# A fused attention and expert kernel: first loads moved ahead, corners without transposition, maxima turned a step later

## The chip, the cores and the metric

The kernel runs on one core of one Trainium2 chip. The metric is device time of one execution in microseconds (us); before the change it is 2748.67 us, the median of three runs (2747.48 to 2751.28).

## The reference

Input is x of shape (2, 2048, 256). One layer of attention with 16 heads of 16 channels is followed by a layer norm, then a dense mixture of two experts out of eight, chosen once per batch entry, and two more layer norms. Cut to what the change touches, with pos = arange(2048):

```python
q, k, v = proj(Wq, bq), proj(Wk, bk), proj(Wv, bv)        # (B, 16, S, 16)
idx  = clip(pos[None, :] - pos[:, None], -20, 20) + 20
attn = softmax((q @ k^T + einsum('bhqd,qkd->bhqk', q, rel_k[idx])) / 4)
x    = attn @ v + einsum('bhqk,qkd->bhqd', attn, rel_v[idx])
out  = x @ Wo.T + bo
```

Outside a band of 20 positions around the diagonal the relative term is one of two constants per query, which is folded into two versions of the keys. Inside the band it differs for each pair and has to be added.

## The kernel before, in words

Four blocks follow each other, each with its own engine programs and semaphores: `setup` (small tables), `project`, `attention`, `experts`.

`project` runs over 8 chunks of 512 tokens. First all four weights are turned by PE (L274), and DVE copies them out of PSUM (L357) after it has added up the biases (L345 to L353). Per chunk PE turns the input (L284), multiplies with the weights (L293, L300), ACT adds biases (L318, L323), and ACT, DVE and POOL split queries and keys into three bf16 parts. SP stores them to DRAM: 20 stores for a chunk (L229, L233), and the load of a later chunk's input (L216) stands between them on SP's queue. ACT's first act is a wait for the bias sums (L307).

`attention` runs over 8 groups (4 heads of one batch entry), each with 4 chunks of 512 queries (qc 0 to 3), each with 16 steps of 128 keys, in the order of the table ORDER. PE does in every step the second products of two pairs of heads (`second`, transposed scores, L835 to L844), on which ACT takes the exponential (L954), and the values of the step before (`values`, L863). The softmax needs each row's maximum ahead of that. So between these parts PE works through a stream of jobs for the next chunk: "m" scores for maxima (L817), reduced by DVE (L1089, and L1094 where the band crosses, the window), "d" row products of queries with the band's table (L756), copied and sent to DRAM by ACT (L932 to L938), and "r", the turning of the maxima (L780). Behind a chunk's last "m" (CLOSING) DVE reduces the maxima and splits them into three bf16 parts in five small operations (`split_rows`, L1132 to L1136); "r" transposes these, DVE copies them (L1098), and SP writes them as three more rows of the queries (L636), which the next chunk's first step waits for. Jobs go through a ring of three PSUM banks: PE waits until DVE has taken the job three before. The function `plan` deals the jobs out to the 16 steps (so many a step, by the counts of the PLAN_ lines L581 to L586), and `places_of` says behind how many jobs of a step the two pairs and the values stand.

The band's rows come back from DRAM, skewed, as `near` (L653, L655), and the two 32x32 corners that reach into neighbouring tiles as `side` (L660, L662), three copies of each. DVE transposes `side` into `corner` (L1069) at the first window job of a chunk (NEXT), POOL splits this into bf16 parts `cparts` in four operations behind step 11 (`split_corners`, L998 to L1009), and PE adds them with the help of `pick`, a shifted identity as weights (L844).

At the start of `attention` SP loads queries, keys and values of group 0 (L612, L620, L627, 48 issues and 4 more), then the near and side rows, once ACT has written the seven row products of chunk 0.

Of the kernel before, what the change touches and what calls it, by code (L numbers as in the profile page):

```python
# [166 lines left out]

def project(nc, t, x, wq, bq, wk, bk, wv, bv, wo, rel_k, rel_v):


    with ExitStack() as ctx:
# [39 lines left out]
        def _(sp):  # L211
# [28 lines left out]
            load(1)  # L240
            with nc.allow_non_contiguous_dma("small biases"):
# [8 lines left out]
                sp.dma_start(rrow[:, 1, :], rel_v[NREL - 1, :].partition_broadcast(P)).then_inc(s_b, 16)  # L250
            sp.wait_ge(s_zero, 1)
# [6 lines left out]
            for n in range(1, B * NC):  # L258
                if n + 1 < B * NC:
                    load(n + 1)  # L260
                store(n - 1)
            store(B * NC - 1)
# [80 lines left out]
        def _(dve):  # L343
            chain = Count(s_bias_chain)
            dve.wait_ge(s_b, B_LOADS)  # L345
# [8 lines left out]
            for i in range(4):  # L354
                dve.wait_ge(s_wt, i + 1)
                dst = wt[:, i, :, :] if i < 3 else t["wot"][:, :, :]
                dve.tensor_copy(dst, ps[:, i, :].rearrange("p (k o) -> p k o", k=KE)).then_inc(s_wtc, 1)  # L357
# [81 lines left out]
def attention(nc, t):  # L439
# [7 lines left out]
    with ExitStack() as ctx:  # L447
        sb = lambda n, s, d: ctx.enter_context(nc.sbuf_tensor(n, s, d))
        sem = lambda n: ctx.enter_context(nc.semaphore(n))
        qs = sb("qs", [KR + PARTS, QC, HG, CH], BF16)  # L450
        ks = sb("ks", [KR + PARTS, 2, HG, S], BF16)
# [3 lines left out]
        corner = sb("corner", [HP * PARTS, 2, HG * TPC, HP], F32)  # L455
        cparts = sb("cparts", [HP * PARTS, 2, 2, HG * TPC, HP], BF16)
        pick = sb("pick", [HP * PARTS, 2, P], BF16)
# [16 lines left out]
        (s_q, s_q1, s_k, s_v, s_qmid, s_kmid, s_qlast, s_kend, s_knear, s_krest, s_vnear, s_vrest, s_ones, s_job, s_taken, s_mc, s_mready,  # L474
         s_row, s_st, s_exp, s_pv, s_pw, s_oc, s_rcp, s_out, s_pwz, s_seen, s_copied, s_less, s_held,
         s_turned, s_summed) = [sem(n) for n in (
             "q_loaded", "q_next_loaded", "k_loaded", "v_loaded", "q_mid_loaded", "k_mid_loaded", "q_last_loaded", "k_end_loaded", "k_near_loaded", "k_rest_loaded",
# [6 lines left out]
        s_side, s_corner, s_split, s_pick = sem("side_loaded"), sem("corner_turned"), sem("corner_split"), sem("pick_ready")  # L484
# [82 lines left out]
        def plan(counts, *runs):  # L567
# [10 lines left out]
            assert not jobs, jobs  # L578
            return steps

        PLAN_B = plan([4, 4, 5, 5, 6], (0, AT_B + K1, JB[K1:]), (0, AT_C, JC[:EARLY]))  # L581
# [4 lines left out]
        PLAN_A = plan([4] * 8 + [5], (1, AT_A + AHEAD, JA[AHEAD:]), (1, AT_B, JB[:K1]))  # L586
# [20 lines left out]
        def _(sp):  # L607
            def load_q(go, a, e, s):
                for r, part in enumerate(Q_PART):
# [136 lines left out]
        def _(pe):  # L746
# [122 lines left out]
            def places_of(mine):  # L869

                kinds = [job[0] for _, _, job in mine]
                if "r" not in kinds:
                    return (1, 2, 4)
# [880 lines left out]
```

## Time and profile before

| | |
|---|---|
| median of 3 runs | 2748.67 us (2747.48 to 2751.28) |
| profiled execution | 2752.43 us, its span 2750.5 us |
| busy over the span | PE 88%, DVE 68%, ACT 48%, POOL 25% |
| mean granted clock of TensorE | 0.947 of full speed |

How to read it: a span is the time from the first to the last instruction of one profiled execution. PE is TensorE's matmuls, PEld its weight loads, DVE VectorE, ACT ScalarE, POOL GpSimd, SPq and ACTq the DMA issues of SyncE and ScalarE. A busy share is an average over stages that have different limits, so the windows by stage are to be read beside it. In the timeline a row has start, duration, engine, line, operation, output and input, the count of merged instructions, and in brackets the idle time before it with what ended it.

### The profile page before, as it was taken

How to read it: one execution, taken by the hardware profiler on the slowest of the kernel's cores; microseconds unless marked ns; L12 is line 12 of the kernel's file. 1: busy time of each engine (PE TensorE's matmuls, PEld its weight loads, DVE VectorE, ACT ScalarE, POOL GpSimd, SP SyncE). 2: the span in 40 equal slices, each digit the busy share in tenths (PEclk: the TensorE clock that was granted, in tenths of full speed). 3: DMA queues.
4: the chain of work that ended last, by engine and by line, in shares of the span. 5: the costliest groups of instructions: out<-in, count | busy, mean ns of one | idle time of the engine just before them, and what ended most of it. 6: DMA issues, size and time to landing. Idle time of an engine off the chain costs nothing. (4 is left out here: it accounts for less than half of the span.)

```text
span 2750.5 us, 45013 instructions
## 1 busy us (share of the span) xinstructions
PE 2414.1 (88%) x16280; PEld 1131.1 (41%) x16280; DVE 1863.2 (68%) x4905; ACT 1316.1 (48%) x1541; POOL 687.7 (25%) x1025
## 2 busy tenths in 40 slices
PE   4837999999899999999999999899999669989998
PEld 2511333433433343343334334333433446656656
DVE  3947887887788888878788877888886243332223
ACT  2511655455456645555564565565456313332222
POOL 1551323232223323222231322223133120000000
PEclk9955999999999999999999999999999879999999
DMA  4983233434423342442334235333422330001000
GB/s 161 283 235 88 64 70 81 85 70 96 96 68 71 83 85 56 106 101 66 69 86 83 56 90 105 77 72 86 82 51 48 76 107 16 8 24 61 8 8 16
DMA packets 459095, 219.64 MB, mean 80 GB/s; under 512 B 246902, under 2 KB 448122, under 8 KB 458874
## 3 DMA queue, kind: packets, MB, share of 16 engines
q1 hardware_dynamic: 367514, 175.71, 27.6%
q10 hardware_dynamic: 91360, 41.05, 5.6%
q8 instruction: 130, 2.13, 0.3%
q14 instruction: 91, 0.75, 0.1%
HBM read 133.22 MB, written 83.02 MB: 79 GB/s over the span
## 5 line engine op out<-in xcount | busy, mean ns | idle before, releaser
L1089 DVE TENSOR_REDUCE mx<-sc_ps 128x1 f32<-128x512 f32 (+5 forms) x2368 | 1255.6, 569 | 302.4 <-PE sc_ps L817 286.2
L954 ACT ACTIVATE pr<-st_ps 128x1024 f32<-128x1024 f32 x1024 | 999.4, 1022 | 781.1 <-PE st_ps L837 512.6
L817 PE MATMUL sc_ps<-ks,qs 96*128 96x512 bf16 (+3 forms) x2432 | 733.4, 364 | 105.9 <-DVE mx L1094 31.1
L837 PE MATMUL st_ps<-qs,ks 99*128 99x512 bf16 (+3 forms) x2304 | 623.4, 353 | 9.1 <-DMA qs<-mt 4.5
L863 PE MATMUL o_ps<-pr,vs 128*32 128x512 f32 (+4 forms) x5120 | 558.4, 527 | 0.5 <-ACT pr L954 0.5
L1029 POOL COPY pw<-pr 32x128 f32<-32x128 f32 (+3 forms) x752 | 230.0, 306 | 1142.9 <-ACT pr L954 1043.0
L817 PEld LDWEIGHTS sc_ps<-ks,qs 96*128 96x128 bf16 x2432 | 199.3, 98 | 623.1 <-DVE mx L1089 258.0
L837 PEld LDWEIGHTS st_ps<-qs,ks 99*128 99x128 bf16 x2304 | 216.0, 100 | 211.6 <-ACT pr L954 82.4
L1478 PE MATMUL hp_ps<-x1t,w1s 128*128 128x512 f32 x512 | 233.2, 609 | 20.7 <-ACT hid L1554 16.5
L1554 ACT ACTIVATE hid<-hp_ps,b1s 128x512 f32<-128x512 f32 x128 | 86.1, 686 | 275.1 <-PE hp_ps L1478 274.9
L1675 DVE SCALAR_TENSOR_TENSOR y<-op_ps,wb,y 128x256 f32<-128x256 f32 x60 | 24.9, 478 | 279.6 <-PE op_ps L1492 279.6
L1492 PE MATMUL op_ps<-w2s,hid 128*128 128x256 f32 x960 | 212.3, 382 | 0.0
L1094 DVE CUSTOM_DVE_ANT_0 near<-sc_ps,near 128x160 f32<-128x160 f32 (+1 forms) x704 | 203.6, 289 | 0.0
L1492 PEld LDWEIGHTS op_ps<-w2s,hid 128*128 128x128 f32 x960 | 184.2, 192 | 32.4 <-issue 7.6
L863 PEld LDWEIGHTS o_ps<-pr,vs 128*32 128x32 f32 x5120 | 110.0, 109 | 188.0 <-issue 131.5
L932 ACT ACTIVATE band_rows<-sc_ps 128x332 f32<-128x332 f32 (+1 forms) x215 | 110.1, 512 | 127.6 <-PE sc_ps L756 113.8
L1018 POOL TENSOR_TENSOR near<-near,mneg 128x2048 f32<-128x2048 f32 x32 | 115.4, 3607 | 205.6 <-PE sc_ps L791 180.1
L1478 PEld LDWEIGHTS hp_ps<-x1t,w1s 128*128 128x128 f32 x512 | 97.5, 194 | 142.7 <-issue 109.0
L835 PE MATMUL st_ps<-ident,near 128*128 128x128 f32 x512 | 141.3, 276 | 1.9 <-ACT pr L954 1.2
L756 PE MATMUL sc_ps<-line,qs 96*128 96x166 bf16 x528 | 75.5, 242 | 43.2 <-DMA qs<-q_parts 30.3
L1396 POOL TENSOR_TENSOR xbeta<-x,rows 128x256 f32<-128x256 f32 x32 | 27.2, 890 | 318.5 <-DVE z L1591 318.5
L844 PEld LDWEIGHTS st_ps<-cparts,pick 96*128 96x128 bf16 x960 | 72.8, 97 | 35.8 <-issue 1.3
(154 smaller groups left out, 1697.6 us busy)
## 6 DMA issues: line engine op xcount, KB each, us to landing
near<-skewed_rows SPq DMA_DIRECT2D x32, 1280.0 KB, 7.4
skewed_rows<-band_rows ACTq DMA_DIRECT2D x98, 220.5 KB, 3.1
skewed_rows<-band_rows ACTq DMA_DIRECT2D x117, 147.0 KB, 2.1
k_parts<-parts SPq DMA_DIRECT2D x64, 192.0 KB, 3.4
qs<-q_parts SPq DMA_DIRECT2D x192, 64.0 KB, 2.8
ks<-k_parts SPq DMA_DIRECT2D x144, 64.0 KB, 2.4
ks<-k_parts SPq DMA_DIRECT2D x48, 192.0 KB, 6.1
v_ones<-vst SPq DMA_DIRECT2D x64, 136.0 KB, 2.3
```

Of the source, the lines that this page charges most:

```text
L817: mm = pe.matmul(bank[:, a - lo:e - lo], qs[0:KR, qc, h, q0:q0 + P], ks[0:KR, kind, h, a:e], start=(i == 0), stop=True, skip_group_check=True)
L835: mm = pe.transpose(st[:, h, place:place + P], near[:, qc % 2, row + kt, HP:HP + P], ident[:, :])
L837: mm = pe.matmul(st[:, h, a - CH * qc:e - CH * qc], ks[:, kind, h, P * kt:P * kt + P], qs[:, qc, h, a - CH * qc:e - CH * qc], start=(i == ...
L863: mm = pe.matmul(ops[HP * h:HP * h + HP, a - CH * qc:e - CH * qc], vs[:, kind, place:place + HP], pr[:, n % PRB, h, a - CH * qc:e - CH * q ...
L932: act.activation(band_rows[:, i, 0:n, :].rearrange("p n w -> p (n w)"), sc[:, at % RING, 0:RW * n], ACT.Copy).then_inc(s_copied, 1)
L954: act.activation(pr[:, n % PRB, 2 * pair:2 * pair + 2, :], st[:, 2 * pair:2 * pair + 2, :], ACT.Exp).then_inc(s_exp, 1)
L1018: pool.tensor_tensor(own, own, mneg[:, :].unsqueeze(2).to_broadcast([P, HG * TPC, P]), ALU.add).then_inc(s_less, 1)
L1029: pool.tensor_copy(pw[a:e, :, lo:lo + m], pr[a:e, n % PRB, :, lo - CH * qc:lo - CH * qc + m]).then_inc(s_pw, 1)
L1089: ins = dve.tensor_reduce(mx[:, row, place:place + 1], bank[:, a:e], AX.X, ALU.max)
L1094: ins = dve.tensor_tensor_reduce(part, bank[:, a:e], part, 1.0, LOWEST, ALU.add, ALU.max, mx[:, row, place:place + 1])
L1478: mm = pe.matmul(hp[:, f % 2, :], w1s[:, k, kk, P * f:P * f + P], x1t[:, b, kk, CH * c:CH * (c + 1)], start=(kk == 0), stop=(kk == KE - 1))
L1492: mm = pe.matmul(op[:, k, i // 2, E * (i % 2):E * (i % 2) + E], hid[:, m % 2, f, P * i:P * i + P], w2s[:, k, f, :], start=(f == 0), stop=( ...
```

## The change

Four edits, in the order of the diff. (1) `load_queries` and `load_keys` take the place of SP's two helpers; the tiles `qs` and `ks` and four semaphores are made ahead of `project`, which issues 24 of group 0's loads itself: 6 after the stores of chunk 4, 12 after those of chunk 5, 6 after those of chunk 6. (2) In `project` DVE copies the weights ahead of the bias sums, and load(1) stands behind the bias loads. (3) `corner` and its transposition are gone: POOL splits `side` itself, into a `cparts` padded with zeros, and PE's corner product takes `cparts` as weights (cut so that the corner stands at one end) and `pick`, a plain identity of 32 columns, as the moving side, which transposes. The reload of `side` waits for POOL's split in place of the transposition. (4) `plan` puts "r" and all jobs behind it off to the next step and spreads them over three steps, and `places_of` puts both pairs of that step ahead of "r"; counts of two plans rise so that the closing job comes a step earlier. In `attention` the first loads are in a new order, near and side rows ahead of most.

```diff
             mm.then_inc(s_turn, 1)
 
 
+def load_queries(sp, t, group, a, e, s):
+
+    for r, part in enumerate(Q_PART):
+        sp.dma_start(t["qs"][HD * r:HD * r + HD, a:e, :, :].rearrange("d c h t -> d (c h) t"),
+                     t["qp"][group, part, a:e].rearrange("c (h d) t -> d (c h) t", d=HD)).then_inc(s, 16)
+
+
+def load_keys(sp, t, group, kind, a, e, s):
+
+    for r, part in enumerate(K_PART):
+        sp.dma_start(t["ks"][HD * r:HD * r + HD, kind, :, a:e],
+                     t["kp"][group, kind, part][:, a:e].rearrange("(h d) t -> d h t", d=HD)).then_inc(s, 16)
+
+
 def project(nc, t, x, wq, bq, wk, bk, wv, bv, wo, rel_k, rel_v):
...
             load(0)
-            load(1)
             with nc.allow_non_contiguous_dma("small biases"):
...
                 sp.dma_start(rrow[:, 1, :], rel_v[NREL - 1, :].partition_broadcast(P)).then_inc(s_b, 16)
+            load(1)
             sp.wait_ge(s_zero, 1)
...
                 store(n - 1)
+                if n == NC + 1:
+                    for i in range(2):
+                        sp.wait_ge(s_st[i], stored(NC - 2 + i))
+                    load_queries(sp, t, 0, 0, 1, t["s_q"])
+                elif n == NC + 2:
+                    load_keys(sp, t, 0, 1, 0, 2 * CH, t["s_k"])
+                    load_queries(sp, t, 0, 1, 2, t["s_q1"])
+            load_keys(sp, t, 0, 1, 2 * CH, (QC - 1) * CH, t["s_kmid"])
             store(B * NC - 1)
...
             chain = Count(s_bias_chain)
+            for i in range(4):
+                dve.wait_ge(s_wt, i + 1)
+                dst = wt[:, i, :, :] if i < 3 else t["wot"][:, :, :]
+                dve.tensor_copy(dst, ps[:, i, :].rearrange("p (k o) -> p k o", k=KE)).then_inc(s_wtc, 1)
+
             dve.wait_ge(s_b, B_LOADS)
...
             dve.wait_ge(s_bias, 1)
-            for i in range(4):
-                dve.wait_ge(s_wt, i + 1)
-                dst = wt[:, i, :, :] if i < 3 else t["wot"][:, :, :]
-                dve.tensor_copy(dst, ps[:, i, :].rearrange("p (k o) -> p k o", k=KE)).then_inc(s_wtc, 1)
 
...
         sem = lambda n: ctx.enter_context(nc.semaphore(n))
-        qs = sb("qs", [KR + PARTS, QC, HG, CH], BF16)
-        ks = sb("ks", [KR + PARTS, 2, HG, S], BF16)
+        qs, ks = t["qs"], t["ks"]
+        s_q, s_q1, s_k, s_kmid = t["s_q"], t["s_q1"], t["s_k"], t["s_kmid"]
         vs = sb("vs", [P, 2, QT * HG * VW + 2 * (HP - VW)], F32)
         near = sb("near", [P, 2, HG * TPC, WIN], F32)
         side = sb("side", [HP * PARTS, 2, HG * TPC, HP], F32)
-        corner = sb("corner", [HP * PARTS, 2, HG * TPC, HP], F32)
-        cparts = sb("cparts", [HP * PARTS, 2, 2, HG * TPC, HP], BF16)
-        pick = sb("pick", [HP * PARTS, 2, P], BF16)
+        cparts = sb("cparts", [HP * PARTS, 2, HG * TPC, P + HP], BF16)
+        pick = sb("pick", [HP * PARTS, HP], BF16)
         band_rows = sb("band_rows", [P, 2, 3, RW], F32)
...
                     k = len(jobs) - 1
                 steps.append([jobs.pop(0) for _ in range(min(k, len(jobs)))])
             assert not jobs, jobs
+            turned = [i for i, mine in enumerate(steps) if any(job[0] == "r" for _, _, job in mine)]
+            if turned:
+
+                i = turned[0]
+                k = [job[0] for _, _, job in steps[i]].index("r")
+                left = steps[i][k:] + [one for mine in steps[i + 1:] for one in mine]
+                steps[i] = steps[i][:k]
+                each = -(-len(left) // min(QT - 1 - i, 3))
+                for j in range(i + 1, QT):
+                    steps[j], left = left[:each], left[each:]
+                assert not left
             return steps
 
-        PLAN_B = plan([4, 4, 5, 5, 6], (0, AT_B + K1, JB[K1:]), (0, AT_C, JC[:EARLY]))
+        PLAN_B = plan([5, 5, 5, 6], (0, AT_B + K1, JB[K1:]), (0, AT_C, JC[:EARLY]))
         PLAN_B0 = plan([6], (0, AT_B + len(JWT), JB0), (0, AT_C, JC[:EARLY]))
         PLAN_C1 = plan([4, 5, 5], (0, AT_C + EARLY, JC[EARLY:LATE]))
         PLAN_C2 = plan([5], (0, AT_C + LATE, JC[LATE:]), (1, AT_A, JA[:AHEAD]))
         PLAN_C2_END = plan([5], (0, AT_C + LATE, JC[LATE:]))
-        PLAN_A = plan([4] * 8 + [5], (1, AT_A + AHEAD, JA[AHEAD:]), (1, AT_B, JB[:K1]))
+        PLAN_A = plan([4] * 3 + [5], (1, AT_A + AHEAD, JA[AHEAD:]), (1, AT_B, JB[:K1]))
         NONE = [[] for _ in range(QT)]
 
         V_CUT = (TPC, NT)
...
             def load_q(go, a, e, s):
-                for r, part in enumerate(Q_PART):
-                    src = (t["qp"][go[1], part] if isinstance(go[0], int) else
-                           t["qp"][bass.ds(go[0] + go[1], 1), part].rearrange("o c r t -> (o c) r t"))
-                    sp.dma_start(qs[HD * r:HD * r + HD, a:e, :, :].rearrange("d c h t -> d (c h) t"),
-                                 src[a:e].rearrange("c (h d) t -> d (c h) t", d=HD)
-                                 ).then_inc(s, 16)
+                load_queries(sp, t, sum(go), a, e, s)
 
             def load_k(go, kind, a, e, s):
-                for r, part in enumerate(K_PART):
-                    src = (t["kp"][go[1], kind, part] if isinstance(go[0], int) else
-                           t["kp"][bass.ds(go[0] + go[1], 1), kind, part].rearrange("o c t -> (o c) t"))
-                    sp.dma_start(ks[HD * r:HD * r + HD, kind, :, a:e], src[:, a:e].rearrange("(h d) t -> d h t", d=HD)
-                                 ).then_inc(s, 16)
+                load_keys(sp, t, sum(go), kind, a, e, s)
 
...
 
-            load_q((0, 0), 0, 1, s_q)
-            load_ahead((0, 0), None)
-            load_first((0, 0), None)
-            load_rest((0, 0), None)
-            load_near((0, 0), 0, None)
-            load_near((0, 0), 1, None)
+            first = (0, 0)
+            load_k(first, 0, 0, CH, s_knear)
+            load_k(first, 1, P * NT, S, s_kend)
+            load_near(first, 0, None)
+            load_q(first, 2, LQ, s_qmid)
+            load_v(first, 1, 0, P * NT, s_v)
+            load_v(first, 1, P * NT, S, s_vnear)
+            load_v(first, 0, 0, CH, s_vnear)
+            load_rest(first, None)
+            load_near(first, 1, None)
             sp.wait_ge(s_taken, NR0 + len(JA))
...
                         for h in (2 * pair, 2 * pair + 1):
-                            mm = pe.matmul(st[:, h, place:place + HP], pick[:, edge, :],
-                                           cparts[:, qc % 2, edge, TPC * h + qt - TPC * qc, :],
+                            first = HP * (1 - edge)
+                            mm = pe.matmul(st[:, h, place:place + HP],
+                                           cparts[:, qc % 2, TPC * h + qt - TPC * qc, first:first + P], pick[:, :],
                                            start=False, stop=True, skip_group_check=True)
...
 
-                kinds = [job[0] for _, _, job in mine]
-                if "r" not in kinds:
-                    return (1, 2, 4)
-                end = kinds.index("r")
-                begin = max([k + 1 for k, (_, _, job) in enumerate(mine) if job in CLOSING and k < end], default=min(1, end))
-                return (begin, max(begin, end - 1), end)
+                if mine and mine[0][2][0] == "r":
+                    return (0, 0, 1)
+                end = [k + 1 for k, (_, _, job) in enumerate(mine) if job in CLOSING]
+                return (end[0], end[0] + 1, end[0] + 2) if end and end[0] < 4 else (1, 2, 4)
 
...
                     pool.memset(vs[:, kind, place:place + HP - VW], 0.0).then_inc(s_ones, 1)
                     pool.wait_ge(s_ones, 2 + 2 * kind + (first > 0))
                     pool.sem_inc(s_seen, 1)
-            pool.memset(pick[:, :, :], 0.0).then_inc(s_pick, 1)
+            pool.memset(cparts[:, :, :, :], 0.0).then_inc(s_pick, 1)
             pool.wait_ge(s_pick, 1)
             pool.sem_inc(s_seen, 1)
             for j in range(PARTS):
-                for edge, place in ((0, P - HP), (1, 0)):
-                    rows = slice(HP * j, HP * j + HP)
-                    pool.tensor_copy(pick[rows, edge, place:place + HP], t["identb"][rows, rows]).then_inc(s_pick, 1)
-                    pool.wait_ge(s_pick, 2 * j + edge + 2)
-                    pool.sem_inc(s_seen, 1)
+                rows = slice(HP * j, HP * j + HP)
+                pool.tensor_copy(pick[rows, :], t["identb"][rows, rows]).then_inc(s_pick, 1)
+                pool.wait_ge(s_pick, j + 2)
+                pool.sem_inc(s_seen, 1)
             pool.sem_inc(s_pw, 1)
 
             def split_corners(go, qc):
 
                 done = [val(go, 4 * QC, 4 * qc + i + 1) for i in range(4)]
-                parts = cparts[:, qc % 2, :, :, :]
-                pool.wait_ge(s_corner, val(go, QC, qc + 1))
+                parts = cparts[:, qc % 2, :, :].rearrange("p x (n k) -> p n x k", k=HP)[:, 4::-4, :, :]
+                pool.wait_ge(s_side, val(go, SIDES * QC, SIDES * (qc + 1)))
                 pool.sem_inc(s_seen, 1)
-                pool.tensor_copy(parts, corner[:, :, :, :]).then_inc(s_split, 1)
+                pool.tensor_copy(parts, side[:, :, :, :]).then_inc(s_split, 1)
                 pool.wait_ge(s_split, done[0])
                 pool.sem_inc(s_seen, 1)
-                pool.tensor_tensor(corner[0:2 * HP, :, :, :], corner[0:2 * HP, :, :, :], parts[0:2 * HP], ALU.subtract
+                pool.tensor_tensor(side[0:2 * HP, :, :, :], side[0:2 * HP, :, :, :], parts[0:2 * HP], ALU.subtract
                                    ).then_inc(s_split, 1)
                 pool.wait_ge(s_split, done[1])
                 pool.sem_inc(s_seen, 1)
-                pool.tensor_copy(parts[0:2 * HP], corner[0:2 * HP, :, :, :]).then_inc(s_split, 1)
+                pool.tensor_copy(parts[0:2 * HP], side[0:2 * HP, :, :, :]).then_inc(s_split, 1)
                 pool.wait_ge(s_split, done[2])
                 pool.sem_inc(s_seen, 1)
                 rows = slice(HP, 2 * HP)
-                pool.tensor_tensor(parts[rows], corner[rows, :, :, :], parts[rows], ALU.subtract).then_inc(s_split, 1)
+                pool.tensor_tensor(parts[rows], side[rows, :, :, :], parts[rows], ALU.subtract).then_inc(s_split, 1)
                 pool.wait_ge(s_split, done[3])
                 pool.sem_inc(s_seen, 1)
...
                     if job == NEXT[qc]:
-                        turn_corners(go, qc)
                         dve.wait_ge(s_near[qc % 2], val(go, 16 * QC, 32 * (qc // 2 + 1)))
...
         setup(nc, t, rel_k, rel_v)
-        project(nc, t, hidden, wq, bq, wk, bk, wv, bv, wo, rel_k, rel_v)
-        attention(nc, t)
+        with ExitStack() as inner:
+            t["qs"] = inner.enter_context(nc.sbuf_tensor("qs", [KR + PARTS, QC, HG, CH], BF16))
+            t["ks"] = inner.enter_context(nc.sbuf_tensor("ks", [KR + PARTS, 2, HG, S], BF16))
+            for name, signal in (("s_q", "q_loaded"), ("s_q1", "q_next_loaded"), ("s_k", "k_loaded"), ("s_kmid", "k_mid_loaded")):
+                t[name] = inner.enter_context(nc.semaphore(signal))
+            project(nc, t, hidden, wq, bq, wk, bk, wv, bv, wo, rel_k, rel_v)
+            attention(nc, t)
         experts(nc, t, hidden, bo, w1, b1, w2, b2, wr, br, gamma, beta, out)
```

## Rows read from the trace of the kernel before

**Rows 1.** Windows: start:end, length; PE, PEld, DVE, ACT, POOL busy; PEclk, DMA, GB/s.

```profile
38.90:174.60 135.70, 96.81 (x320) 56.97 (x320) 100.25 (x121) 60.11 (x81) 65.70 (x25) 0.90 0.80 251
174.60:252.90 78.30, 42.92 (x111) 10.09 (x111) 43.75 (x123) 6.64 (x13) 32.51 (x18) 0.50 0.68 157
252.90:2115.40 1862.50, 1710.56 (x13436) 697.28 (x13437) 1519.62 (x4046) 1054.29 (x1190) 524.83 (x883) 0.97 0.36 78
```

**Rows 2.** Waits of PE, long part: us, times, longest.

```profile
PE sc_ps L780 <- DVE mparts L1136: 50.7, 31, 2.7
PE sc_ps L817 <- DVE mx L1089: 27.4, 115, 0.4
```

**Rows 3.** Timeline, start of the projections.

```profile
33.66 2.82 DVE L351 TENSOR_TENSOR vbias<-vrow,rrow 128x16 f32<-128x16 f32 x32
...
40.26 1.28 ACT L313 ACT_TABLE_LOAD   x1 [40.26 <-PE proj_ps L284]
...
42.20 8.70 PE L293 MATMUL proj_ps<-xt,wt 128*128 128x512 f32 x16 [1.18 <-ACT xt L313]
```

**Rows 4.** Timeline of SP's queue, last store of the projections and loads.

```profile
167.64 4.50 SPq L233 DMA_DIRECT2D v_ones<-vst  x8
...
185.80 2.80 SPq L612 DMA_DIRECT2D qs<-q_parts  x6
```

**Rows 5.** Timeline, start-up of attention, ACT and DVE.

```profile
179.83 0.59 ACT L932 ACTIVATE band_rows<-sc_ps 128x498 f32<-128x498 f32 x1 [29.36 <-PE sc_ps L756]
...
197.28 0.45 ACT L932 ACTIVATE band_rows<-sc_ps 128x332 f32<-128x332 f32 x1 [1.42 <-DMA side_rows<-band_rows]
...
198.43 17.51 DVE L1089 TENSOR_REDUCE mx<-sc_ps 128x1 f32<-128x512 f32 x28 [38.90 <-PE sc_ps L817]
220.93 1.24 DVE L1069 STREAM_TRANSPOSE corner<-side 96x1024 f32<-96x1024 f32 x1 [4.99 <-DMA side<-skewed_rows]
```

**Rows 6.** DMA issues, with KB each and median us to landing.

```profile
side_rows<-band_rows ACTq DMA_DIRECT2D x117, 4.8 KB, 2.1
```

**Rows 7.** Timeline of PE, the turning of the maxima in four chunks.

```profile
794.60 0.33 PE L780 MATMUL sc_ps<-identb,mparts 128*16 128x128 bf16 x3 [1.97 <-DVE mparts L1136]
...
850.74 0.33 PE L780 MATMUL sc_ps<-identb,mparts 128*16 128x128 bf16 x3 [1.51 <-DVE mparts L1136]
...
906.48 0.33 PE L780 MATMUL sc_ps<-identb,mparts 128*16 128x128 bf16 x3 [2.66 <-DVE mparts L1136]
...
963.48 0.33 PE L780 MATMUL sc_ps<-identb,mparts 128*16 128x128 bf16 x3 [0.76 <-DVE mparts L1136]
```

**Rows 8.** Timeline of PE, last steps of a chunk without jobs.

```profile
856.93 1.04 PE L837 MATMUL st_ps<-qs,ks 99*128 99x512 bf16 x4
...
857.89 1.06 PE L863 MATMUL o_ps<-pr,vs 128*32 128x512 f32 x8
...
858.89 1.28 PE L837 MATMUL st_ps<-qs,ks 99*128 99x512 bf16 x4
```

**Rows 9.** Timeline of POOL and DVE at two turnings.

```profile
792.09 2.12 POOL L1009 TENSOR_TENSOR cparts<-corner,cparts 32x1024 bf16<-32x1024 f32 x1 [0.18 <-POOL cparts L1005]
...
792.19 2.05 DVE L1135 CAST mparts<-mrest 128x16 bf16<-128x16 f32 x1
...
850.53 2.12 POOL L1009 TENSOR_TENSOR cparts<-corner,cparts 32x1024 bf16<-32x1024 f32 x1 [0.18 <-POOL cparts L1005]
```

**Rows 10.** The corners: window of L1069 alone, timeline, page's group of L844.

```profile
252.90:2115.40 1862.50, 38.32 (x31) 0.97 0.36 78
...
937.69 0.38 PE L817 MATMUL sc_ps<-ks,qs 96*128 96x512 bf16 x1 [1.02 <-DVE mx L1094]
...
L844 PEld LDWEIGHTS st_ps<-cparts,pick 96*128 96x128 bf16 x960 | 72.8, 97 | 35.8 <-issue 1.3
```

**Rows 11.** Windows from the third turning to the fourth, two groups.

```profile
661.84:723.17 61.33, 55.62 (x383) 20.76 (x384) 45.95 (x124) 36.09 (x40) 18.88 (x29) 0.94 0.38 91
906.48:963.48 57.00, 52.59 (x384) 20.16 (x385) 45.67 (x124) 35.98 (x40) 18.87 (x29) 1.00 0.41 98
```

More of the change, by code:

```diff
@@ L473, in attention @@
         ops = ctx.enter_context(nc.psum_tensor("o_ps", [P, CH], F32))
-        (s_q, s_q1, s_k, s_v, s_qmid, s_kmid, s_qlast, s_kend, s_knear, s_krest, s_vnear, s_vrest, s_ones, s_job, s_taken, s_mc, s_mready,
+        (s_v, s_qmid, s_qlast, s_kend, s_knear, s_krest, s_vnear, s_vrest, s_ones, s_job, s_taken, s_mc, s_mready,
          s_row, s_st, s_exp, s_pv, s_pw, s_oc, s_rcp, s_out, s_pwz, s_seen, s_copied, s_less, s_held,
          s_turned, s_summed) = [sem(n) for n in (
-             "q_loaded", "q_next_loaded", "k_loaded", "v_loaded", "q_mid_loaded", "k_mid_loaded", "q_last_loaded", "k_end_loaded", "k_near_loaded", "k_rest_loaded",
+             "v_loaded", "q_mid_loaded", "q_last_loaded", "k_end_loaded", "k_near_loaded", "k_rest_loaded",
              "v_near_loaded", "v_rest_loaded", "ones_ready", "job_done", "job_taken", "max_chain", "max_split",
@@ L483, in attention @@
         s_near = [sem(f"near_loaded{i}") for i in range(2)]
-        s_side, s_corner, s_split, s_pick = sem("side_loaded"), sem("corner_turned"), sem("corner_split"), sem("pick_ready")
+        s_side, s_split, s_pick = sem("side_loaded"), sem("corner_split"), sem("pick_ready")
         SIDES = 16 * 2 * PARTS
@@ L657, in load_near @@
                 if last or qc:
-                    hold(s_corner, val(go, QC, qc))
+                    hold(s_split, val(go, 4 * QC, 4 * qc))
                 for j in range(PARTS):
@@ L905, in _ @@
             pe.wait_ge(s_ones, 5)
-            pe.wait_ge(s_pick, 1 + 2 * PARTS)
+            pe.wait_ge(s_pick, 1 + PARTS)
             chunk((0, 0), 0, PLAN_B0)
@@ L1063, in link @@
                 dve.wait_ge(s_mc, val(go, 4 * QC, number))
-            def turn_corners(go, qc):
-                dve.wait_ge(s_side, val(go, SIDES * QC, SIDES * (qc + 1)))
-                wait(dve, s_split, val(go, 4 * QC, 4 * qc))
-                dve.transpose(corner[:, :, :, :].rearrange("p e x q -> p (e x q)"),
-                              side[:, :, :, :].rearrange("p e x k -> p (e x k)")).then_inc(s_corner, 1)
             def take(go, job, at):
```

## The prediction

> **What bounds the kernel now.** I read the windows by stage first, then PE's waits, then the timeline where stages meet. Three stages have three limits [rows 1]. In the projections (38.9 to 174.6) PE is busy 97 of 136 us while DMA stands at 0.80; SP's queue issues almost without a break up to 167.64 + 4.50 = 172.1 [rows 4], and that is the bound. The first 78 us of attention are a start-up in which the engines work one after another: PE 43 us busy, DVE 44, granted clock 0.50. The long part, 1862 us, has PE busy 1711 and DVE 1520: PE sets the pace, and where it stops it stops for DVE. The largest such stop is the one before the transposition of the split maxima (L780, "turning" below): 50.7 us in 31 waits; the waits for a free bank of the ring are short, 27.4 us in 115 of the largest kind [rows 2]. The expert stage isn't touched and keeps its time.
>
> **Part 1, the start of the projections.** DVE's bias sums end at 33.66 + 2.82 = 36.5; the weights are copied behind them, PE waits for these, and the first product of chunk 0 starts at 42.2 [rows 3]. With the weights copied first PE can turn chunk 0 some 9 us earlier, but ACT still waits for the bias sums ahead of its first copy, and that is late next. load(1) behind the bias loads brings them forward by its issue, 0.5 us: sums done at 36.0, table load 1.28, copy 0.6, product at 38.0. Gain 4.2 us. load(1) is wanted at chunk 1 only, some 14 us after chunk 0, which hides its delay.
>
> **Part 2, 24 loads inside the projections.** They go onto the queue that bounds this stage, 6 + 12 + 6 issues at 2.80/6 = 0.47 us [rows 4], 11.3 us, and every store behind them moves by that. load(7) has only the first six ahead of it (2.8 us), so PE is late by no more, and its results for chunk 7 lie ready before SP comes to them. End of the block: 174.6 - 4.2 + 11.3 = 181.7. If the DMA engines' bytes set the pace and not the issues, it is some 4 us less.
>
> **Part 3, start-up of attention.** DVE began its first maxima at 198.43, 23.8 us after the block began: about 5 us for the queries, then seven copies of row products by ACT from 179.83 to 197.73, each of which waits for the landing of the rows written two copies earlier, up to 4 us, while SP's 48 loads share the DMA engines [rows 5]. Now the queries lie ready, and SP issues only 12 loads before it has to wait for these very rows. With a landing of 2.1 us [rows 6] a pair of copies takes 2.1 + 0.45 + 0.9 = 3.5 us, the seven some 11 in place of 17.9; DVE starts at 181.7 + 12.7 = 194.4, 4.0 us earlier. If the landings stay slow it starts 2.5 later. Its 28 reductions (17.5 us) follow. Then it stood 5.0 us for the side rows and spent 1.24 on the transposition; now the near and side rows are second on SP's queue, with some 16 us to land, and both go: 6.2 us. POOL's setup grows by the larger clearing, which has tens of us until the first chunk. Start-up in all -10.2 us (bounds +1 and -15).
>
> **Part 4, the maxima turned a step later, and jobs spread.** After a chunk's closing job PE runs two pairs of second products and the values of a step and then waits for DVE's chain of five small operations: 1.97, 1.51, 2.66 and 0.76 us in the four chunks of a group [rows 7], the same in every group. The change puts one more step's two pairs ahead of the turning, 857.89 - 856.93 = 0.96 us [rows 8]. Three waits of four shrink by 0.96 and the fourth goes: 22 x 0.96 + 7 x 0.76 + 0.36 (the first, shorter one) = 27 of the 50.7 us. The maxima's rows then have two steps with jobs ahead of the next chunk, so nothing new is late, except in the last group, where no jobs fill them: +1. Behind the turning, jobs packed into one step wait for the ring, 0.2 us at a time, some five times a group; over three steps that goes, 1.2 x 7.75 groups = 9 us. Earlier jobs in PLAN_A and PLAN_B only move work that PE has anyway; I cost them at nothing, and if five window jobs a step make PE wait for DVE it is about 1 us a group, which stays in the range.
>
> What is left of the wait is seen in the chain. One of its casts takes 2.05 us and ends at 794.24, within 0.03 of the end of POOL's operation at 792.09 + 2.12 [rows 9]; where POOL is quiet the wait is the 0.76 one.
> The Trainium skill's page "SBUF — State Buffer", section "SBUF: two separate sides", says that DVE and GpSimd share a port pair as an exclusive lock held for a whole instruction, and that row agrees. By this rule the waits can't go wholly while POOL splits the corners at step 11, as it still does. Were the casts free of POOL, all 50.7 us would go and the sum be 24 us larger.
>
> **Part 5, corners without transposition.** 31 transpositions, 38.3 us, leave DVE in the long part. PE gets between 0 (where it paces) and all 38. Beside one of them it waits 1.02 us for the ring [rows 10], beside the others of that group between 0.2 and 1.05: I take 0.8 for each, 25 us. POOL's split waits for side rows that land before their transposition was due. One wait is new: SP's reload of `side`, with the next group's query and key loads queued behind it, is held until POOL has split the corners before. The split ends at 852.65 [rows 9], and the reload is issued only once the next chunk has begun (858.89), so the wait finds it done; a split 6 us longer would uncover it. PE's corner products keep their number and their 97 ns weight loads, of which there was one for each already [rows 10]; I cost the swapped operands at nothing.
>
> **Part 6, the clock.** After some of the long waits the granted clock falls to its half for some us: from the third turning to the fourth it takes 61.33 us at a mean of 0.94 and 57.00 at 1.00 [rows 11]. The long part's mean is 0.97 [rows 1], so some 110 us run at half and at most 55 are lost. Less is lost where DVE paces. After the change the waits are about 1.0, 0.5, 1.7 and 0, and most of these stretches should go: I take 20 us, bounds 0 and 45.
>
> **Sum.** -10.2 - 27 + 1 - 9 - 25 - 20 = -90 us. Against the profiled execution (2752.4, its span 2750.5) this is 2662; the median of the runs is 3.8 lower, so 2659. This case's own range is 2625 to 2695. Less than 0.2%, 5.5 us, couldn't be told from no change.
>
> **Rivals.**
> (a) Handed back: DVE and PE are coupled by three banks, and what PE gains at one place it waits for at the next. For it: DVE is busy 82% of the long part, and behind the turning the ring holds PE at once. Against: steps without jobs, in which DVE is idle, end each chunk [rows 8]. Start-up -10, half of the turning -13, a third of the corners -8, no clock: about -30, 2719. Chance 0.17.
> (b) The waits go wholly and the clock stays up: -14 - 50 - 9 - 38 - 40 = -151, 2598. It needs DVE's chain to come ahead of POOL's operations, and with 1.24 us less before it that may be so in some chunks. A mixture with the forecast lies near 2625. Chance 0.18.
> (c) Slower: POOL's split, which now writes at a pitch of 160 elements, takes much longer. It takes 6.9 us today and ends at 852.65 in the tightest case, 6.2 ahead of the next chunk's first product at 858.89 [rows 8, 9]. Up to 13 us nothing is late; from 6.9 + 6.2 + 90/31 = 16 us on it eats the whole gain. At 17: 31 x 4 - 90 = +34, 2783. Against: the old form already wrote runs of 32 in two halves, and the count of elements is the same. Chance 0.04.
> (d) The start-up gets no shorter: the 24 issues only change places and the rows land as slowly as before. Then -79, 2670, inside the forecast's own range.
> (e) No change within 0.2%, where (a) meets the low bound of each part: 0.03.
>
> The forecast has 0.58. Range 2612 to 2712: it reaches into (b) and nearly to (a). Faster 0.93, same 0.03, slower 0.04.
>
> **What would show it.** The block of the projections ends some 7 us later, DVE's first maxima stand near 194 with no stop before the first window job; the turning waits about 1.0, 0.5, 1.7 and 0, the casts before it still ending with POOL's operations; hardly a stretch at half clock; the long part near 1782 us. It is wrong if the waits only move to the ring (a), if POOL's split outgrows its 6.9 us (c), or if PE waits for chunk 7's input in the projections.

## The result and the profile after

The changed kernel takes 2706.0 us (median of 4 runs, 2703.1 to 2707.9), the kernel before 2748.1 beside it: a ratio of 0.985, 95% interval 0.982 to 0.988. The change is faster, by 42 us (1.5%) where 90 were forecast. The profiled execution took 2706.9 us, its span 2704.8.

The windows by stage of the changed kernel: start and end, length, busy us and instructions of PE, its weight loads, DVE, ACT and POOL, granted clock, DMA share, GB/s. The three rows answer to [rows 1].

```profile
38.90:180.50 141.60, 96.82 (x310) 56.27 (x308) 99.67 (x119) 58.22 (x79) 65.66 (x24) 0.85 0.84 257
180.52:243.80 63.28, 42.89 (x111) 10.11 (x111) 42.52 (x122) 6.64 (x13) 35.97 (x15) 0.50 0.74 163
243.80:2068.60 1824.80, 1690.47 (x13433) 698.18 (x13434) 1491.38 (x4014) 1054.59 (x1190) 524.13 (x882) 0.97 0.36 79
```

The projections end 5.9 us later and the start-up of attention is shorter. Of the long part 38 us went where some 80 were forecast, and its granted clock is 0.97 as before. What PE waits for in it (us in total, times, longest):

```profile
PE sc_ps L845 <- DMA ks<-k_parts: 30.1, 14, 3.5
PE sc_ps L808 <- DVE mparts L1154: 29.8, 22, 2.1
PE sc_ps L845 <- DVE mx L1107: 20.6, 76, 0.4
PE sc_ps L845 <- DVE on L1142: 19.1, 22, 1.1
```

Against [rows 2] the turning waits fell from 50.7 to 29.8 us, by 21 where the forecast took off 27. But the first row is one that was small in the kernel before: PE waits for the landing of keys, 14 times, 30.1 us. The same row of the kernel before:

```profile
PE sc_ps L817 <- DMA ks<-k_parts: 4.8, 6, 1.5
```

Where the time went is seen from the distance between turnings. The turnings are numbered as in [rows 7]; each kind of stretch is summed over all groups of the profiled execution (8, 8, 8 and 7 stretches), in us:

| | start of attention's first turning | 4th to next 1st | 1st to 2nd | 2nd to 3rd | 3rd to 4th | last turning |
|---|---|---|---|---|---|---|
| before | 247.9 | 558.0 | 447.3 | 452.9 | 409.1 | 2115.3 |
| after | 238.9 | 553.3 | 429.0 | 426.8 | 422.1 | 2070.1 |
| difference | -9.1 | -4.7 | -18.3 | -26.1 | **+13.0** | -45.2 |

Three kinds of stretch gained, and the one from the third turning to the fourth got longer. It holds chunk 3, whose steps take their jobs from PLAN_A. Timeline of PE there (start, us, engine and line, operation, in brackets the idle time before it and who ended it):

```profile
904.68 0.38 PE L845 MATMUL sc_ps<-ks,qs 96*128 96x512 bf16 x1
907.62 0.38 PE L845 MATMUL sc_ps<-ks,qs 96*128 96x512 bf16 x1 [2.56 <-DMA ks<-k_parts]
...
924.71 0.38 PE L845 MATMUL sc_ps<-ks,qs 96*128 96x512 bf16 x1 [2.86 <-DMA ks<-k_parts]
```

and two windows of the same kernel, before the first of these two products and behind it:

```profile
904.00:907.60 3.60, 1.06 (x11) 0.73 (x12) 1.66 (x9) 1.85 (x2) 1.04 (x4) 1.00 0.28 60
907.60:911.00 3.40, 3.38 (x16) 1.21 (x17) 1.35 (x6) 0.18 (x1) 0.79 (x3) 0.56 0.00 0
```

SP issues the first six loads of these keys from 901.04 on, behind PE's last products on the old ones. The row with x12 merges two sets of six; the last row, of a narrower window, shows the second set:

```profile
897.12 0.35 SPq L651 DMA_DIRECT2D vs<-v_ones  x1
900.36 0.60 PE L865 MATMUL st_ps<-qs,ks 99*128 99x512 bf16 x2
901.04 21.75 SPq L178 DMA_DIRECT2D ks<-k_parts  x12
...
919.49 3.31 SPq L178 DMA_DIRECT2D ks<-k_parts  x6
```

`ks` has one buffer. SP may load the next group's keys over chunk 0's only once the fifth step of chunk 3 (counted from one, in the order of ORDER) has read them, and over the last ones only behind the ninth: these are the holds with NEAR and END ahead of `load_k`. SP's queue was not late: it stood idle from 897.47 until PE ended the fifth step's products at 900.96. The first product that reads new keys came 6.6 us after SP's first issue, of which the six issues take 2.8 (0.47 each), so it waited; the second came 5.2 us after the first issue of its own six. Behind the first wait PE ran at a granted clock of 0.56, where it had been 1.00. The loads can't come earlier, since the old keys are in use; it is the job that came earlier. With `[4] * 8 + [5]` the first job on the new keys of chunk 0 stood in the seventh step and the first on the last keys in the eleventh; with `[4] * 3 + [5]` they stand in the sixth and the tenth, right behind the steps that release the loads.

### The profile page after: what moved, and what is told of

Read it like the earlier page. It is cut to its first block and busy times, and to the rows that moved or that the text cites. A ratio compares the mean times of both kernels' runs of the same rounds, so it can differ in the third digit from the quotient of the medians.

```text
span 2704.8 us, 44976 instructions
## 1 busy us (share of the span) xinstructions
PE 2396.9 (89%) x16280; PEld 1132.9 (42%) x16280; DVE 1835.0 (68%) x4873; ACT 1317.3 (49%) x1541; POOL 691.4 (26%) x1022
## 5 line engine op out<-in xcount | busy, mean ns | idle before, releaser
L845 PE MATMUL sc_ps<-ks,qs 96*128 96x512 bf16 (+3 forms) x2432 | 724.8, 361 | 101.2 <-DMA ks<-k_parts 30.1
L865 PE MATMUL st_ps<-qs,ks 99*128 99x512 bf16 (+3 forms) x2304 | 612.2, 348 | 9.0 <-DMA qs<-mt 4.6
L892 PE MATMUL o_ps<-pr,vs 128*32 128x512 f32 (+4 forms) x5120 | 567.3, 532 | 0.5 <-ACT pr L981 0.5
L1693 DVE SCALAR_TENSOR_TENSOR y<-op_ps,wb,y 128x256 f32<-128x256 f32 x60 | 24.9, 478 | 280.2 <-PE op_ps L1510 280.2
L1414 POOL TENSOR_TENSOR xbeta<-x,rows 128x256 f32<-128x256 f32 x32 | 27.2, 883 | 318.7 <-DVE z L1609 318.7
L873 PEld LDWEIGHTS st_ps<-pick,cparts 96*128 96x128 bf16 x960 | 73.1, 97 | 36.5 <-issue 2.4
```

The costliest lines, as they stand in the source:

```text
L845: mm = pe.matmul(bank[:, a - lo:e - lo], qs[0:KR, qc, h, q0:q0 + P], ks[0:KR, kind, h, a:e], start=(i == 0), stop=True, skip_group_check=True)
L865: mm = pe.matmul(st[:, h, a - CH * qc:e - CH * qc], ks[:, kind, h, P * kt:P * kt + P], qs[:, qc, h, a - CH * qc:e - CH * qc], start=(i == ...
L892: mm = pe.matmul(ops[HP * h:HP * h + HP, a - CH * qc:e - CH * qc], vs[:, kind, place:place + HP], pr[:, n % PRB, h, a - CH * qc:e - CH * q ...
```

## Experiments

Each was timed beside the kernel before, which took 2749.1 us beside experiments 1 and 2, 2750.8 beside 3 to 6 and 2746.9 beside 7, so times of different experiments compare to some 4 us. "Half clock" below is the time between 275 us and the last turning in which the trace's clock records show the lower of TensorE's two levels: 99 us in 17 stretches before, 85 us in 23 after. Steps in words are counted from one (the fifth step); the code, with its `i == 11`, and the recorded texts count from zero.

**1. Each part by itself.** Three kernels, each the kernel before with one part of the diff: edits 1 and 2 (weights first, 24 loads in the projections, the new order of the first loads), edit 3 (corners), and edit 4 (maxima turned a step later, with both raised counts).

> The kernel before with the first two edits alone: group 0's first 24 loads inside the projections, the new order of the first loads of attention, weights copied ahead of the bias sums. If the start-up is worth what the two traces say (246.7 against 237.7 for the end of chunk 0's maxima, 5 of it the side rows' stall), it is 7 to 10 us faster than before, some 2739. If the gain of the start-up needs the corners' new form, it is under 4.

> The kernel before with the corners' edit alone: POOL splits the side rows, no transposition on DVE. Theory 1 (PE gets most of what leaves DVE where windows are DVE-bound): 15 to 25 us faster, and the turning waits stay 2.0, 1.5, 2.7, 0.8, since the casts end with POOL's operations. Theory 2 (handed back to the ring and to the next wait): under 8 us.

> The kernel before with the new planning alone (maxima turned a step later, counts of PLAN_A and PLAN_B raised). Theory 1 (PLAN_A's earlier jobs run into key loads that SP may not issue yet): the stretches before the first, second and third turning gain 2 to 3 us each, the stretch from the third to the fourth loses 1 to 3, so 15 to 25 us faster in all, with some 30 us of PE waits for the keys' DMA. Theory 2 (no such waits without the other edits, as the keys' loads and the jobs shift together): no DMA waits, 35 to 45 us faster.

| | median us | ratio, 95% interval | against before |
|---|---|---|---|
| start-up alone | 2741.7 | 0.997, 0.996 to 0.998 | -7 |
| corners alone | 2727.2 | 0.992, 0.990 to 0.993 | -22 |
| plan alone | 2730.8 | 0.993, 0.991 to 0.994 | -18 |
| all together | 2706.0 | 0.985, 0.982 to 0.988 | -42 |

They add up to 47, near the 42 of the whole, so hardly anything is lost between the parts. Each gain lies in the first range that was expected for it. Two are about what the forecast gave them (10 and 25), and the third is short of its 27 for the turnings, 9 for the ring and what the clock was to give. PE's waits with the plan alone:

```profile
PE sc_ps L791 <- DVE mparts L1145: 29.7, 22, 2.2
PE sc_ps L828 <- DMA ks<-k_parts: 27.2, 12, 3.5
```

The wait for keys is here without the other edits, with 27.2 us; with the corners alone it is 3.7 us and with the start-up alone 4.8, as before. The corners alone left the turning waits where they were:

```profile
PE sc_ps L779 <- DVE mparts L1127: 50.5, 30, 2.7
```

so their 22 us come from DVE's time and not from the turnings. PE's wait for the ring behind the window reductions is the row that fell, from 23.7 us in the same window of the kernel before to

```profile
PE sc_ps L816 <- DVE mx L1085: 12.3, 48, 1.0
```

**2. The changed kernel with the old counts of PLAN_A.** The counts alone, with the turning a step later and all else kept:

```diff
-        PLAN_A = plan([4] * 3 + [5], ...
+        PLAN_A = plan([4] * 8 + [5], ...
```

> The changed kernel with PLAN_A's counts as before (4 jobs in each of the first eight steps, then 5); all else as changed. Theory 1 (key loads): the 30 us of PE waits for the keys' DMA fall under 6, the stretch from the third to the fourth turning falls from 60 to 54 or 56 us, and the kernel is 25 to 45 us faster than the changed one, 2660 to 2680. Theory 2 (PE would have waited there for DVE anyway): the waits change their name and the time stays within 8 us of the changed kernel's.

2663.3 us (2661.9 to 2668.7), ratio 0.969 (0.968 to 0.971): 43 us faster than the changed kernel, as the first theory expected. Timeline of SP and PE at the same place of the same group; from SP's first issue to the waiting product it is 6.6 us again, but the product is due 5.6 us behind that issue where it was due 4.0 behind it:

```profile
893.25 17.65 SPq L178 DMA_DIRECT2D ks<-k_parts  x12
...
899.89 0.38 PE L845 MATMUL sc_ps<-ks,qs 96*128 96x512 bf16 x1 [1.04 <-DMA ks<-k_parts]
```

The waits for keys are 5.2 us in 6 in place of 30.1 in 14, half clock is 51 us in 14 stretches in place of 85 in 23, and the stretches from the third turning to the fourth sum to 386.4 in place of 422.1. The sizes close: 24.9 us of waits, and 34 us less at half clock, which are worth at most 17, make at most 42; the two profiled executions are 39 us apart and the medians 43.

**3. Counts between the two.** `[4] * 5 + [5]`, which should move one of the two jobs out of its step and leave the other.

> The changed kernel with PLAN_A between the two: 4 jobs in each of five steps, then 5. By the counts the first job on the keys of chunk 0 stands at the start of step 6 (step 5 in the changed kernel, 6 with the old counts), the first on the keys of chunk 3 still in step 9 (step 10 with the old counts), two jobs later in it. Theory 1 (key loads released after steps 4 and 8): the first of the two DMA waits of a group goes, the second stays at 1.5 to 2.5 us; time between the two kernels, 2675 to 2695. Theory 2 (the loads' waits come from SP's queue being late as a whole): both waits shrink alike.

2685.4 us (2680.9 to 2690.0), ratio 0.976 (0.973 to 0.978), half way as expected, but not by the expected detail. Both waits are still there and both are shorter, 23.4 us in 14 in place of 30.1; at the same place of the group, PE's timeline:

```profile
905.64 0.38 PE L845 MATMUL sc_ps<-ks,qs 96*128 96x512 bf16 x1 [1.98 <-DMA ks<-k_parts]
...
919.86 0.38 PE L845 MATMUL sc_ps<-ks,qs 96*128 96x512 bf16 x1 [1.87 <-DMA ks<-k_parts]
```

So a wait isn't there or gone by the number of the step alone: the first job moved only from the end of the sixth step to the start of the seventh, the second two jobs back within the tenth, and each wait lost a part. The other part of the gain is clock, 58 us at half in 14 stretches.

**4. Both old counts.** PLAN_B too goes back, in the kernel of experiment 2:

```diff
-        PLAN_B = plan([5, 5, 5, 6], ...
+        PLAN_B = plan([4, 4, 5, 5, 6], ...
```

> The changed kernel with both plans' counts as before. The stretch from the fourth turning to the next group's first takes 70.5 us with the raised PLAN_B and took 70.3 with corners alone. Theory 1 (PLAN_B's rise only moves work that PE has anyway): within 4 us of the kernel with the old PLAN_A alone (2663). Theory 2 (it costs, as the plan-only kernel's stretch of 72.5 against 71.4 suggests): 6 to 10 us faster than that, 2655.

2653.9 us (2647.4 to 2658.9), ratio 0.965 (0.963 to 0.967), 9 us below experiment 2, as the second theory expected. The raised counts of PLAN_B cost as well, though no load stands behind them. Its turning waits and ring waits:

```profile
PE sc_ps L845 <- DVE mx L1107: 29.3, 110, 0.4
PE sc_ps L808 <- DVE mparts L1154: 20.8, 22, 1.5
```

The turning waits fell from 29.8 to 20.8, by the first turning of each group (2.14 to 0.84), half clock is 10 us in 3 stretches in place of 51 in 14, and the stretches from the first turning to the second sum to 409.5 in place of 430.5. (The two profiled executions are 17 us apart, the medians 9.) The first turning in the changed kernel, in the timeline of DVE, POOL and PE:

```profile
766.74 0.25 DVE L1150 TENSOR_REDUCE mneg<-mx 128x16 f32<-128x96 f32 x1
...
767.19 2.12 POOL L1027 TENSOR_TENSOR side<-side,cparts 64x1024 f32<-64x1024 f32 x1 [0.18 <-POOL cparts L1024]
767.24 2.11 DVE L1152 TENSOR_TENSOR mrest<-mneg,mparts 128x16 f32<-128x16 f32 x1
...
769.48 1.03 POOL L1031 CAST cparts<-side 64x1024 bf16<-64x1024 f32 x1 [0.17 <-POOL side L1027]
769.59 0.95 DVE L1154 TENSOR_TENSOR mparts<-mrest,mparts 128x16 bf16<-128x16 f32 x1
...
770.68 0.27 PE L808 MATMUL sc_ps<-identb,mparts 128*16 128x128 bf16 x2 [2.14 <-DVE mparts L1154]
```

Two operations of 16 elements, begun 0.05 and 0.11 us behind POOL's, end within 0.04 us of them: 2.11 and 0.95 us each. The same two are 0.17 us where POOL is quiet. With both old counts the chain is hardly better off; it is the casts that are long then:

```profile
755.41 0.25 DVE L1150 TENSOR_REDUCE mneg<-mx 128x16 f32<-128x96 f32 x1
755.70 0.74 DVE L1151 CAST mparts<-mneg 128x16 bf16<-128x16 f32 x1
...
756.59 2.12 POOL L1035 TENSOR_TENSOR cparts<-side,cparts 32x1024 bf16<-32x1024 f32 x1 [0.18 <-POOL cparts L1031]
756.69 2.06 DVE L1153 CAST mparts<-mrest 128x16 bf16<-128x16 f32 x1
757.04 1.22 PE L865 MATMUL st_ps<-qs,ks 99*128 99x512 bf16 x4
...
759.11 0.27 PE L808 MATMUL sc_ps<-identb,mparts 128*16 128x128 bf16 x2 [0.85 <-DVE mparts L1154]
```

The chain takes 3.80 us with the raised counts (766.74 to 770.54) and 3.55 with the old ones (755.41 to 758.96), in POOL's split both times. What differs is PE's work beside it: 1.80 us in the one (to 768.54, where the wait begins), 2.85 in the other (to 758.26). PLAN_B's raised counts do not bring the closing job into an earlier step, as PLAN_A's do. It stays in the thirteenth, as the second job in place of the fifth, but the turning then opens the fourteenth step; with the old counts it opens the fifteenth, and the two pairs of one more step (757.04) stand ahead of it. Of the 1.30 us that the wait lost 1.05 are this work of PE and 0.25 the shorter chain. A smaller part is another wait of PE, for `on` (L1142): 19.6 us and at longest 1.1 in experiment 2's kernel, with 6 of its 14 half-clock stretches behind such waits; 16.7 us, at longest 0.8 and no such stretch here.

**5. The split moved away from the chain.** Behind the ninth step in place of the twelfth, in experiment 2's kernel, so that POOL is done before the closing job:

```diff
-                    if i == 11 and following:
+                    if i == 8 and following:
```

> The kernel with the old PLAN_A counts, and POOL's split of the corners behind step 8 in place of step 11. Theory 1 (DVE's chain is held by POOL's operations): no operation of the chain takes over 0.4 us, the turning waits of 2.1, 0.5, 1.5 and 0 fall to under 0.3 each, and with them stretches at half clock; 20 to 40 us faster than 2663. Theory 2 (PE waits for the last reductions, and the chain hides behind nothing): the long operations go, the waits stay above 1 us in two chunks; under 8 us.

2625.6 us (2620.3 to 2628.2), ratio 0.954 (0.952 to 0.956), 38 us below experiment 2. Two of the chain's operations there, over all 32 chunks (duration in ns: min, median, max):

```profile
L1152 DVE TENSOR_TENSOR mrest<-mneg,mparts x32: 174/174/176, 238.4 to 1988.1; 128x16 f32<-128x16 f32 x32
...
L1153 DVE CAST mparts<-mrest x32: 174/174/176, 238.6 to 1988.3; 128x16 bf16<-128x16 f32 x32
```

None of the four operations behind the chain's reduction (0.25 us) is longer than 0.18 us, PE waits nowhere for the turning in the window from 250 to 2060, and the window of its long part has the full clock:

```profile
255.00:1991.00 1736.00, 1648.33 (x13416) 686.62 (x13412) 1442.65 (x4005) 1050.26 (x1187) 528.95 (x884) 1.00 0.38 83
```

**6. The same in the kernel before.** Nothing of the change, only `if i == 9 and following:` in place of `i == 11`.

> The kernel before, with POOL's split behind step 9 in place of step 11 and nothing else. Theory 1 (port): the waits of 2.0, 1.5, 2.7 and 0.8 all fall to about 0.8, the one of the chunk where POOL is quiet; 25 to 45 us faster, as much as the new planning gained at the turnings. Theory 2: under 8 us.

2680.1 us (2679.9 to 2681.3), ratio 0.975 (0.972 to 0.977): 70 us off for one constant, more than the whole change brought. The cast that was 0.17 to 2.05 us, and its wait:

```profile
L1135 DVE CAST mparts<-mrest x32: 174/175/300, 249.3 to 2042.5; 128x16 bf16<-128x16 f32 x32
```

```profile
PE sc_ps L780 <- DVE mparts L1136: 18.9, 24, 2.4
```

The turning waits of a group were 1.97, 1.51, 2.66 and 0.76 us [rows 7] and are 0, 0.50, 0.93 and 0.76. The longest of the 24, 2.4 us, is the very first turning, which [rows 2] leaves out; without it 16.5 us are left of the 50.7. That is 34 us of the 70; half clock fell from 99 us to 14, worth at most 43. So a microsecond of waiting cost up to another one in clock. The 70 lie well above the 25 to 45 that were expected; the waits alone would have stayed within them.

**7. The two causes apart.** The split at `i == 8` in the kernel with both old counts, and in the changed kernel with its own counts.

> The changed kernel with both plans' counts as before and POOL's split behind step 8. Theory 1 (PLAN_B's rise hurts only through the chain's stay behind POOL, which lengthens the first turning's wait from 0.8 to 2.1): with the split gone from there it makes no difference, so within 4 us of 2626. Theory 2 (PLAN_B's rise has a price of its own): 8 to 12 us faster, 2616.

> The changed kernel with its own counts and POOL's split behind step 8. Theory 1 (two separate causes): the turning waits go, the 30 us of waits for the keys' DMA stay or grow by the time that PE now comes earlier; 15 to 35 us slower than the same with the old PLAN_A (2626), so 2640 to 2660. Theory 2 (the keys' waits are only what is left over from the turnings' delays): they go too, and it is within 5 us of 2626.

With both old counts 2623.4 us (2622.0 to 2630.5), ratio 0.955 (0.953 to 0.957), the same as experiment 5 within the intervals: once the split is out of the way, the raised PLAN_B costs nothing that can be told from noise. Its 9 us of experiment 4 need both, the long chain and PE's missing work beside it. With both raised counts 2663.7 us (2657.6 to 2665.5), ratio 0.969 (0.967 to 0.971), 38 above experiment 5, a little more than the range that was expected. PE's largest wait there is

```profile
PE sc_ps L845 <- DMA ks<-k_parts: 29.6, 14, 3.2
```

which is the keys' wait as in the changed kernel. The two causes are separate, each worth about 40 us: the counts of PLAN_A (2706 to 2663, 2664 to 2626) and the place of the split (2706 to 2664, 2663 to 2626). The changed kernel with the old PLAN_A and the split at `i == 8` takes 125 us less than the kernel before beside it and 80 less than the changed one.

## Why the forecast was wrong

**The step that failed** is in part 4: "Earlier jobs in PLAN_A and PLAN_B only move work that PE has anyway; I cost them at nothing". They cost 52 us (2706.0 against 2653.9 with both old counts). Some 43 of these are PLAN_A's, as 25 us of waits for keys and, behind them, half clock. About 9 are PLAN_B's: at the first turning of a group its raised counts took away again the two pairs that edit 4 had put ahead of the turning, while POOL's split still held the chain. The time of 2706.0 lies 6 us inside the stated range of 2612 to 2712, outside the case's own 2625 to 2695, and the gain is less than half of the forecast's; that the wide range holds it is no merit of the mechanism. With both old counts the kernel takes 2653.9, 5 us from the forecast of 2659, though not by its sizes alone: the clock gave more there than the 20 us counted on (half clock from 99 us to 10, worth at most 44) and the ring gave nothing. It was within reach: two holds of SP's queue stand in the code, for the fifth and the ninth step of chunk 3, and the kernel before already showed the wait at its edge, 4.8 us in 6 for keys among PE's waits. The text priced a moved job only by PE's time and never asked what has to have landed before it.

The rest, by the steps of the forecast:

- **Part 1** held in its path, and gave 5.9 us for the 4.2. The first product of chunk 0 starts at 36.28 (38.0 forecast, 42.2 before), behind ACT's copy, which waits for the bias sums as the text said. The table load of 1.28 us, which the sum put behind the bias sums, was done before them: ACT had been idle for 5.75 us. The timeline of PE, and of ACT ahead of it:

```profile
36.28 9.46 PE L315 MATMUL proj_ps<-xt,wt 128*128 128x512 f32 x16 [7.53 <-DVE xt L397]
```

```profile
35.44 0.60 ACT L335 ACTIVATE xt<-proj_ps 128x512 f32<-128x512 f32 x1 [5.75 <-DVE vbias L378]
```

- **Part 2** held: end at 180.5, forecast 181.7, and most of the difference is part 1's. PE did wait for chunk 7's input, 4.03 us where it had waited 1.23, which is the 2.8 us of the six issues ahead of load(7), and it moved nothing at the end, as the text said; that this wait would speak against the forecast was too strict a sign.
- **Part 3** held: DVE's first maxima start at 195.60 (194.4 forecast, 198.43 before), no stop for the side rows, the first turning 9.1 us earlier for the 10.2 forecast. The start-up alone brought 7 us of time.

```profile
195.60 18.07 DVE L1107 TENSOR_REDUCE mx<-sc_ps 128x1 f32<-128x512 f32 x29 [33.88 <-PE sc_ps L845]
```

- **Part 4, the turning waits**: 2.14, 0.54, 1.47 and 0 us for the 1.0, 0.5, 1.7 and 0 of the forecast. Three are right: one more step's two pairs gave 0.97 to 1.2 us there. At the first the forecast counted them too, but PLAN_B's raised counts had taken them away: PE has 1.80 us of work beside the chain, where it had 1.70 before (from 790.93 to the wait that ends at 794.60 in [rows 7]). With the old counts it is 2.85 and the wait 0.84, and the sum of the waits 20.8 us (forecast 24). The line of DVE before, where the chain starts:

```profile
790.93 0.25 DVE L1132 TENSOR_REDUCE mneg<-mx 128x16 f32<-128x96 f32 x1
```

- **Part 4, the ring waits** behind the turning: 9 us were taken off for them. The row fell from 27.4 to 20.6 us, but with the waits for keys gone it is 24.7, and with both old counts 29.3. Nothing is seen of spreading the jobs; some 4 us of what the row lost in the changed kernel PE spent on waiting for the keys.
- **Part 5** was right in size: 22 us alone for 25, with the rows of POOL's split at 1.03 and 2.1 us each, as before, and 97 ns for the weight loads of the corners. Half clock was 119 us in that kernel, 20 more than before, so up to 10 us of its gain may have been lost again; that was not followed up.
- **Part 6, the clock**, gave at most 7 us: 20 were counted on, half clock fell from 99 to 85 us, and the mean stayed 0.97. Before, 14 of the 17 stretches came behind turnings; in the changed kernel 6 of 23 do, and 12 come behind waits for keys. With both old counts the stretches are nearly gone, as the text expected of the change, and the mean of the window is 1.00:

```profile
255.00:2015.00 1760.00, 1652.80 (x13411) 685.59 (x13410) 1480.03 (x4005) 1047.97 (x1187) 527.34 (x883) 1.00 0.37 82
```

- **The rivals.** (a) gave 2719, nearer to the measured 2706 than the forecast, but its mechanism isn't what happened: the gain wasn't handed back to the ring between DVE and PE. In (b) the waits that go wholly need POOL away from the chain; the clock of 1.00 came with the old counts alone. The kernel of experiment 7 with both old counts shows them together, at 2623 for its 2598. (c) fell: the split takes what it took. (d) fell: with the start-up's edits alone the first turning came 8.5 us earlier.

The lock was seen before the run ("one of its casts ... ends ... within 0.03 of the end of POOL's operation") and was used only to bound a wait. Experiment 6 shows that it was the largest single cost that any of these runs removed. The page "SBUF — State Buffer" of the Trainium skill says under "Who interferes with whom" that a DVE instruction with both inputs in SBUF contends with a GpSimd instruction that reads SBUF, and that issue order decides who blocks. The two TENSOR_TENSOR of the changed kernel in experiment 4 agree: each started 0.05 to 0.11 us after POOL's and lasted until its end.

## What to carry over

Before jobs are moved ahead in a plan, list for each what has to be loaded for it and which step releases that load's buffer: from the first issue to the first use of the keys it was 6.6 and 5.2 us at the two waits shown, 2.8 and 3.3 of it issues. Ask also what a moved job takes away: a closing job and its turning need PE work between them as long as DVE's chain is. And a wait of PE can count nearly twice, once as itself and once in the clock behind it; so when a chain of tiny operations on DVE releases PE, look which POOL operations start beside it, and move these first.

## What had not been expected of the hardware

An operation of 16 elements a partition on DVE took up to 2.11 us in place of 0.17 when it began behind one of POOL's, and not the casts alone: the subtractions, with two operands in SBUF, did so too. Taking POOL's four operations (6.9 us a chunk) out of that place was worth 38 to 70 us, with no instruction less.
